# Score matmuls in runs of four in a shared ring of banks, and one reciprocal for two row sums

## The edit

- Scores are made in runs of four units (two pairs one behind the other, at every fourth slot) instead of pairs at every second slot.
- The separate score banks are gone: scores and jobs share one ring of five banks in the order in which TensorE takes them (`users`, `begin`).
- The stages of a unit have places of their own inside a group of four slots (`UNIT_AT`) instead of common lags; transposes are sorted among the jobs.
- One reciprocal inverts the row sums of two neighbouring units (`invert_sums`); the minimum and the bias of the exponential have four columns instead of two.
- `WEIGH_LAG` goes from 7 to 9, the last step does three halves of weighing, and all places of jobs and side work are new.

```diff
+UNIT_AT = [
+    (0, "max", 0), (0.5, "max", 1), (1.5, "max", 2), (1.75, "exp", 0), (2, "inverse", 1), (2.5, "add", 0),
+    (2.5, "max", 3), (2.75, "exp", 1), (2.75, "add", 1), (3.5, "exp", 2), (4, "add", 2), (4.25, "turn", 0),
+    (4.5, "inverse", 3), (4.5, "exp", 3), (5, "turn", 1), (5.25, "add", 3), (5.5, "take", 0), (6.25, "turn", 2),
+    (6.75, "take", 1), (7, "turn", 3), (7.5, "take", 2), (7.75, "take", 3)]
...
-NORM_LAG = 2
-TURN_LAG = 4
-WEIGH_LAG = 7
-LAST_WEIGH_LAG = 5
-RING = 2
-SCORE_BANKS = 3
+WEIGH_LAG = 9
+LAST_WEIGHS = ((0, 5), (2, 6), (4, 7))
+RING = 5
+SCORES_AT = (0, 0)
...
+        scores = [(slot, "score", u + head) for slot in SLOTS if layer0 for u in self.pairs[slot] for head in range(2)]
+        self.users = [j[1:] for j in sorted(scores + self.jobs, key=lambda j: (int(j[0]) if j[1] == "score" else j[0],
+                                                                               j[1] != "score"))]
+        self.place = {j: n for n, j in enumerate(self.users)}
...
+            def wait_for_reader(plan, s, user, before):
+
+                if user[0] == "score":
+                    exp_bias_written.wait(pe, s, user[1] + 1, back=before)
+                    return
+                signal, back, count = bank_read(plan, *user)
...
             def begin(plan, s, name, index):
 
-                n = plan.order[name, index] - plan.ring
+                n = plan.place[name, index] - plan.ring
...
                 elif n >= 0:
-                    signal, back, count = bank_read(plan, *plan.jobs[n][1:])
-                    signal.wait(pe, s, count, back=back)
...
+                    wait_for_reader(plan, s, plan.users[n], 0)
...
             def score_pair(s, plan, u):
...
-                exp_bias_written.wait(pe, s, u + 2 - SCORE_BANKS)
+                banks = [begin(plan, s, "score", u + head) for head in range(2)]
                 for step, (q, k) in enumerate(((q_hi, k_hi), (q_hi, k_lo), (q_lo, k_hi))):
...
             def step(s, plan):
                 for slot in SLOTS:
-                    lag = LAST_WEIGH_LAG if plan.last else WEIGH_LAG
-                    if plan.unit(slot, lag) and (slot - lag) % NT == NT - 1:
-                        back, u = plan.unit(slot, lag)
-                        weigh(s, plan, back, u // (2 * NT), u // NT % 2)
-                    if plan.layer0 and slot % 2 == 0:
-                        score_pair(s, plan, slot)
-                    if plan.unit(slot, TURN_LAG):
-                        turn(s, *plan.unit(slot, TURN_LAG))
+                    if slot in plan.weighs:
+                        back, half = plan.weighs[slot]
+                        weigh(s, plan, back, half // 2, half % 2)
+                    if plan.layer0:
+                        for u in plan.pairs[slot]:
+                            score_pair(s, plan, u)
                     for name, index in plan.slots[slot]:
-                        job(plan, s, name, index)
+                        if name == "turn":
+                            turn(s, *index)
+                        else:
+                            job(plan, s, name, index)
...
-            def invert_sum(s, back, u):
-
-                i = u % NT
+            def invert_sums(s, back, u):
+
+                pair = slice(u % NT - 1, u % NT + 1)
                 exp_written.wait(dve, s, u + 1, back=back)
-                nc.vector.reciprocal(row_inv[:, i:i + 1], row_sum[:, i:i + 1]).then_inc(inv_written.sem, 1)
+                nc.vector.reciprocal(row_inv[:, pair], row_sum[:, pair]).then_inc(inv_written.sem, 1)
```

More of the change, by code:

```diff
@@ L25 @@
 LAYER0_JOBS = [
-    (0, "value", 0), (0, "value", 1), (2.75, "value", 2), (4.5, "query", 1), (6.25, "key", 1), (7, "value", 3),
-    (8.5, "query", 2), (8.75, "key", 2), (21.5, "query", 3), (22, "key", 3)]
+    (1.25, "query", 1), (1.6, "value", 0), (1.75, "value", 1), (2.6, "value", 2), (5, "key", 1),
+    (5.75, "value", 3), (6, "query", 2), (13, "key", 2), (20.5, "query", 3), (21, "key", 3)]
 LAYER1_JOBS = [
[5 rows of a table removed]
[5 rows of a table added]
 NEXT_JOBS = [
-    (27.75, "query", 0), (28.4, "key", 0)]
+    (29.15, "query", 0), (29.9, "key", 0)]
@@ L39 @@
 LAYER0_SIDE = [
[L40 to L42 removed]
+    (1, "edge_exp", 2), (3, "edge_mask", 2), (4, "edge_sum", 2), (5, "edge_exp", 3), (6, "edge_mask", 3),
+    (9, "edge_sum", 3), (10, "keep_value", 0), (17, "head_split", 0), (26, "head_split", 1)]
 NEXT_SIDE = [
[L44 removed]
@@ L45 @@
-    (31, "edge_sum", 1), (31, "edge_mask", 0), (31, "edge_mask", 1)]
+    (25, "edge_sum", 0), (27, "x_split", 0), (27, "x_split", 1), (27, "edge_exp", 0), (28, "edge_sum", 1),
+    (30, "edge_exp", 1), (31, "edge_mask", 0), (31, "edge_mask", 1)]
 LAYER1_SIDE = [
-    (5, "head_split", 3), (7, "stats0", 0), (7, "stats0", 1), (8, "moments0", 0), (10, "normalize0", 0),
-    (17, "edge_score", 0), (17, "edge_score", 1), (17, "edge_score", 2), (17, "alpha_exp", 0),
-    (18, "alpha_exp", 1), (18, "edge_score", 3), (18, "alpha_exp", 2), (18, "alpha_exp", 3),
@@ L50 @@
-    (20, "alpha_split", 0), (20, "alpha_split", 1), (21, "alpha_split", 2), (22, "alpha_split", 3),
-    (25, "hop1_split", 0), (25, "hop1_split", 1), (28, "moments1", 0), (31, "normalize1", 0)]
+    (1, "head_split", 2), (7, "head_split", 3), (10, "stats0", 0), (11, "stats0", 1), (11, "moments0", 0),
+    (12, "normalize0", 0), (20, "edge_score", 0), (20, "edge_score", 1), (20, "edge_score", 2),
+    (21, "alpha_exp", 0), (22, "alpha_exp", 1), (22, "edge_score", 3), (22, "alpha_split", 0),
+    (22, "alpha_exp", 2), (22, "alpha_exp", 3), (23, "alpha_split", 1), (24, "alpha_split", 2),
@@ L53 @@
+    (24, "alpha_split", 3), (29, "hop1_split", 0), (29, "hop1_split", 1), (31, "normalize1", 0),
+    (31, "moments1", 0)]
 FIRST_JOBS = [
-    (0, "query", 1), (2.25, "value", 0), (3.5, "value", 1), (4, "key", 1), (4.75, "att_product", 0),
-    (5.25, "value", 2), (7, "value", 3), (12.25, "query", 2), (13.75, "key", 2), (14, "query", 3),
-    (19.25, "key", 3), (27.65, "query", 0), (29.4, "key", 0)]
+    (0, "query", 1), (1.35, "value", 0), (2.25, "value", 1), (3.75, "key", 1), (5.25, "att_product", 0),
@@ L57 @@
+    (9, "query", 2), (9, "key", 2), (9.5, "value", 2), (9.6, "value", 3), (12.35, "query", 3), (18, "key", 3),
+    (29.9, "query", 0), (30.65, "key", 0)]
 FIRST_SIDE = [
[L58 to L61, removed]
@@ new lines @@
+    (6, "setup_out", 0), (6, "edge_mask", 3), (8, "setup_hop0", 0), (9, "setup_hop12", 0), (11, "setup_hop0", 1),
+    (12, "setup_out", 1), (12, "keep_value", 0), (14, "setup_out", 2), (14, "setup_hop12", 1),
+    (15, "head_split", 0), (18, "x_split", 0), (22, "x_split", 1), (25, "head_split", 1), (27, "edge_exp", 0),
+    (28, "setup_out", 3), (30, "edge_sum", 0), (30, "edge_sum", 1), (31, "edge_mask", 0), (31, "edge_mask", 1),
+    (31, "edge_exp", 1)]
+LAST_JOBS = [
[5 rows of a table added]
+LAST_SIDE = [
+    (0, "head_split", 2), (3, "head_half", 0), (6, "head_half", 1), (6, "stats0", 0), (7, "stats0", 1),
+    (8, "moments0", 0), (8, "normalize0", 0), (10, "edge_score", 0), (12, "edge_score", 1), (15, "alpha_exp", 0),
+    (16, "alpha_exp", 1), (17, "edge_score", 2), (17, "alpha_split", 0), (17, "alpha_exp", 2),
+    (18, "edge_score", 3), (19, "alpha_split", 1), (20, "alpha_exp", 3), (20, "alpha_split", 2),
+    (21, "alpha_split", 3), (22, "hop1_split", 0), (25, "hop1_split", 1), (31, "moments1", 0),
+    (31, "normalize1", 0)]
@@ L82 @@
 WEIGHTS_SLOT = 25
-NORM_LAG = 2
-TURN_LAG = 4
-WEIGH_LAG = 7
-LAST_WEIGH_LAG = 5
-RING = 2
-SCORE_BANKS = 3
+WEIGH_LAG = 9
+LAST_WEIGHS = ((0, 5), (2, 6), (4, 7))
+RING = 5
+SCORES_AT = (0, 0)
 EARLY = 36
 LAST_RING = 6
+SIDE_BANK = 2
 X_BIAS_SLOT = 14
@@ L110, in __init__ @@
         self.layer0, self.layer1 = layer0, layer1
-        self.slots = {slot: [j[1:] for j in self.jobs if int(j[0]) == slot] for slot in SLOTS}
+        halves = [(4 * half + 3 + WEIGH_LAG, half) for half in range(8)]
+        self.weighs = {slot % 32: (slot // 32, half) for slot, half in halves if (layer1 if slot >= 32 else layer0)}
+        if last:
+            self.weighs = {slot: (1, half) for slot, half in LAST_WEIGHS}
+        self.pairs = {slot: [slot + 2 * n for n in range(2) if slot % 4 == 0 and SCORES_AT[n] == 0] +
+                            [slot for n in range(2) if slot % 4 == SCORES_AT[n] != 0] for slot in SLOTS if layer0}
+        self.units = {kind: {slot: [] for slot in SLOTS} for _, kind, _ in UNIT_AT}
+        self.turns = {slot: [] for slot in SLOTS}
+        places = sorted((4 * quad + place, kind, 4 * quad + r) for quad in range(8) for place, kind, r in UNIT_AT)
+        for back, present in ((1, layer1), (0, layer0)):
+            for place, kind, u in places:
+                if present and int(place) // 32 == back:
+                    self.units[kind][int(place) % 32].append((back, u))
+                    if kind == "turn":
+                        self.turns[int(place) % 32].append((place % 32, "turn", (back, u)))
```

(120 more changed lines are left out.)

10 lines of the change are left out of this document (1 added, 9 removed), and 20 rows, old and new, of tables (LAST_JOBS, LAYER1_JOBS).

## What the kernel has to compute

```python
# layer 0, 8 heads of 64, N = 512
q, k, v = split(x @ W_qkv)
attn = softmax(mask(q @ k.T * scale)) * 0.33
attn = attn + 0.33 * adj + 0.33 * exp(-adj)            # masked
x = layernorm(x + (attn @ v) @ W_out + b_out)
# layer 1, three hops
Xw = x @ Wv + bv
alpha = adj * exp(leaky_relu(sj + si + ab))             # from Xw and aw
T = alpha / (alpha.sum(-1) + 1e-12)
H = x @ Wk[0] + (T @ x) @ Wk[1] + (T @ T @ x) @ Wk[2] + bk.sum(0)
x = layernorm(x + relu(H))
```

## Baseline

| | before |
|---|---|
| median of three runs | 1520.49 us (1520.2 to 1521.28) |
| profiled execution, own time | 1520.15 us |
| span of the profiled execution | 1518.4 us |
| TensorE matmul busy | 1472.7 us (97%) |
| VectorE busy | 1255.4 us (83%) |
| ScalarE busy | 1077.3 us (71%) |
| GpSimd busy | 359.5 us (24%) |
| mean granted TensorE clock | 0.995 |

### Profiler output for the unedited kernel

One profiled execution on the slowest core, in us unless ns is written; L12 is line 12 of the kernel. 1 busy time (PEld: TensorE's weight loads), 2 busy tenths in 40 slices (PEclk: granted clock), 3 DMA queues, 4 the chain that ended last, 5 costly groups with the idle time before them and its releaser, 6 DMA issues.

```text
span 1518.4 us, 29684 instructions
## 1 busy us (share of the span) xinstructions
PE 1472.7 (97%) x10129; PEld 1117.0 (74%) x10129; DVE 1255.4 (83%) x3876; ACT 1077.3 (71%) x2430; POOL 359.5 (24%) x322
## 2 busy tenths in 40 slices
PE   7999999999999999999999999999999999999986
PEld 5567777777777777777777777777777777777765
DVE  7978988889798887988889798888988889788855
ACT  5768667786767868667786767868667686767733
POOL 1014113131221313113231231313212231131301
PEclk9999999999999999999999999999999999999998
DMA  4211010110102011010110102011010110100100
GB/s 155 72 44 43 29 44 29 58 43 29 58 15 72 29 57 44 29 45 29 58 43 29 51 22 73 29 54 47 29 44 29 58 43 29 45 28 29 29 15 14
DMA packets 45204, 65.35 MB, mean 43 GB/s; under 512 B 3584, under 2 KB 23680, under 8 KB 45056
## 3 DMA queue, kind: packets, MB, share of 16 engines
q1 hardware_dynamic: 45056, 63.46, 13.4%
HBM read 55.06 MB, written 8.39 MB: 42 GB/s over the span
## 4 chain that ended last, share of the span: by engine, by line
PE 54%; DVE 24%; issue 12%; ACT 8%; DMA 1%; POOL 0%; SPq 0%; ACTq 0%; DVEq 0%; POOLq 0%
PE turned_bank L706 10%; PE job_bank L514 9%; DVE probs L994 9%; PE job_bank L515 8%; PE job_bank L516 8%; PE score_bank L696 8%; PE out_bank L732 8%; ACT probs L877 2%; ACT x L852 2%; DVE y L1101 2%; DVE y L1095 2%; ACT turned L885 2%; DVE stats L1105 1%; DVE x_lo L1012 1%; DVE q_lo L1012 1%
## 5 line engine op out<-in xcount | busy, mean ns | idle before, releaser
L877 ACT ACTIVATE probs<-probs,exp_bias 128x512 f32<-128x512 f32 x512 | 372.1, 727 | 146.8 <-DVE exp_bias L977 141.9
L977 DVE CUSTOM_DVE_ANT_0 probs<-score_bank,column_bias,row_neg_scale 128x512 f32<-128x512 f32 x512 | 381.6, 745 | 82.9 <-issue 81.4
L994 DVE SCALAR_TENSOR_TENSOR probs<-probs,row_inv,edge_row 128x512 f32<-128x512 f32 x512 | 415.5, 812 | 0.0
L885 ACT ACTIVATE turned<-turned_bank 128x512 f32<-128x512 f32 x512 | 301.5, 589 | 117.9 <-PE turned_bank L706 117.7
L706 PE MATMUL turned_bank<-ident,probs 128*128 128x128 f32 x2048 | 320.8, 280 | 17.1 <-ACT turned L885 15.9
L706 PEld LDWEIGHTS turned_bank<-ident,probs 128*128 128x128 f32 x2048 | 229.3, 141 | 132.7 <-issue 96.9
L1182 POOL TENSOR_TENSOR edge_row<-edge_row,adj_row 128x512 f32<-128x512 f32 x64 | 94.7, 1481 | 509.0 <-ACT edge_row L829 509.0
L732 PE MATMUL out_bank<-turned,value 128*64 128x256 f32 x1536 | 186.9, 385 | 0.0
L732 PEld LDWEIGHTS out_bank<-turned,value 128*64 128x64 f32 x1536 | 101.7, 136 | 61.3 <-issue 10.4
L514 PE MATMUL job_bank<-hop_hi,edge_hi 128*128 128x258 f32 (+1 forms) x480 | 139.3, 290 | 0.0
L516 PE MATMUL job_bank<-hop_hi,edge_lo 128*128 128x258 f32 (+1 forms) x480 | 135.7, 283 | 0.0
(11 more groups left out here) (184 smaller groups left out, 3107.4 us busy)
## 6 DMA issues: line engine op xcount, KB each, us to landing
adj_row<-in_adj_dram SPq DMA_DIRECT2D x16, 1024.0 KB, 6.6
adj_t<-in_adj_t_dram SPq DMA_DIRECT2D x64, 256.0 KB, 2.7
x_turned<-in_x_t_dram SPq DMA_DIRECT2D x16, 512.0 KB, 4.4
mix<-in_x_dram SPq DMA_DIRECT2D x16, 512.0 KB, 3.9
out_dram<-y SPq DMA_DIRECT2D x15, 512.0 KB, 3.1
adj_t<-in_L_gnn_W_qkv_dram SPq DMA_DIRECT2D x2, 512.0 KB, 6.1
mask_in<-in_nodemask_dram SPq DMA_DIRECT2D x16, 64.0 KB, 4.2
edge<-in_L_gnn_W_qkv_dram SPq DMA_DIRECT2D x1, 512.0 KB, 8.4
```

Of the source, the lines that this page charges most:

```text
L877: nc.scalar.activation(half, half, ACT.Exp, bias=exp_bias[:, u % 2:u % 2 + 1], scale=-1.0, accum_out=row_sum[:, i:i + 1]).then_inc(exp_wri ...
L885: nc.scalar.activation(turned[:, u % 2, :, i * P:(i + 1) * P], turned_bank[u % 2][:, :].rearrange("p (j i) -> p j i", j=NT), ACT.Copy).the ...
L977: nc.vector.tensor_tensor_reduce(out=unit_probs(s, u), in0=unit_scores(s, u)[:, :], in1=column_bias[:, :], scale=row_neg_scale[:, i:i + 1] ...
L994: nc.vector.scalar_tensor_tensor(out=unit_probs(s - back, u), in0=unit_probs(s - back, u), scalar=row_inv[:, i:i + 1], in1=edge_row[:, til ...
```

## On the chip

The kernel needs nearly the same time, 0.47% less.

| | before | after |
|---|---|---|
| median | 1520.66 us (1520.2 to 1521.28, 4 runs) | 1514.57 us (1512.81 to 1515.81, 4 runs) |
| span of the profiled execution | 1518.4 us | 1512.8 us |
| TensorE matmul busy | 1472.7 us | 1437.3 us |
| VectorE busy | 1255.4 us | 1295.8 us |

The ratio is 0.9953, with a 95% interval of 0.994 to 0.9967: 6 us faster, outside the range of 1479 to 1512 us, and about a fifth of the forecast gain. By the table TensorE's busy time fell by 35.4 us, and the rest of the span, in which it stands idle, grew from 45.7 to 75.5 us.

What follows compares the result with a forecast made beforehand. TensorE was taken to bound the kernel in all but its first and last stretch. Up to 37 us from fewer score entries, less 8 us of waits and end, left 29 us off 1520.5: about 1492 us, range 1479 to 1512.

Steps and rivals of the forecast that it cites:

- TensorE sets the time, and fewer entries into the scores shorten it: TensorE's stream around score pairs: 128 fewer entries into the scores at 0.29 us each, up to 37 us gained.
- The waits were put at 8 us together with the end: New TensorE waits on VectorE over shared banks, plus one more half of weighing in the last stretch: 8 us lost.
- The joint reciprocal was called off the path: VectorE: 256 of 512 reciprocals at 154 ns go, up to 39 us, none of which bounds the time.
- The way to the slower side: Each of 128 runs makes TensorE wait 0.4 us for banks or weights, 51 us: about 1535 us; chance of slower 0.12.

## Review

### Why the forecast gain came in only by a fifth

The main cause of the measured outcome: running the scores in fours shortened TensorE's stream as forecast, but the shared ring gave it waits on VectorE in every graph, and the new places made the first graph start late. The kernel went from 1520.66 to 1514.57 us, where 1492 us was forecast. TensorE's busy time fell by 35.4 us and its idle time grew by 29.8, from 45.7 to 75.5.

- **TensorE sets the time, and fewer entries into the scores shorten it.** Right. The forecast was 0.29 us for each of 128 entries, 37 us. In the thirteen middle graphs TensorE's stream without its waits got 2.35 us shorter a graph, 0.29 for each of eight entries. With a transpose set between the two pairs again and all else as after, the kernel took 1544.43 us, 30 us more. The Trainium skill, "TensorEngine Tiling (Array Packing)", section Key Properties, says that a change of the tiling mode drains TensorE. The trace agrees: score matmuls work in tiles of 64 rows and the products and transposes around them in the full 128 x 128, and the starts are 0.09 to 0.10 us further apart ahead of the scores, in their first step and behind them, but neither between two score pairs nor from a product to a transpose, which keep the tiles as they are (0.23 us).
- **The waits were put at 8 us together with the end.** This term was mis-sized, and it is the step that failed. TensorE's idle time per graph rose from 0.84 to 2.62 us, 1.78 x 14 = 25 us over fourteen graphs, three times the 8 us and more. Two waits, one of 1.23 and one of 0.58 us in each graph, make it up. The larger: the ring hands the second `hop12` job (the product of the second and third hop) the bank of the last score of a run, and VectorE reaches that score late, after 1.45 us of waiting for ScalarE and an addition of 1.80 us. With that one minimum moved into VectorE's idle gap, the kernel took 1496.99 us, 17.6 us less, and the wait was gone. The last stretch, with one more half of weighing, took only 0.54 us more.
- **Nothing was counted for the start.** The prediction left out that the new lists also order the work ahead of the first graph. The split of the first x moved behind that of the weights, TensorE stood idle for 7.3 us and then ran under a granted clock of 0.63. With this put back alone the kernel took 1507.72 us, 6.9 us less (4.7 us by the profiled execution). With both moved it took 1491.75 us; TensorE was busy for 36.2 us less than in the kernel before and idle for 7.7 us more. So the forecast's two terms, 37 us of gain and 8 us of waits, describe the change without these two losses. That the time meets the forecast 1492 us to a quarter of a microsecond is chance, as these two moves were not part of what was forecast.
- **The joint reciprocal was called off the path.** Right for the old order and wrong for the new. In the kernel before it alone gives 1522.59 us, no gain. In the new order, a reciprocal for each unit right before its addition costs 16 us (1530.67 us), as TensorE there waits longer on what ScalarE and VectorE release; how much of it is the number of reciprocals and how much their new place was not separated. In that form the other parts together are slower than the kernel before by 0.54% (interval 0.39 to 0.69%).
- **The way to the slower side** (0.4 us of waits for each run of four, 51 us) named the right mechanism. Measured were 1.78 us a graph, 0.22 for each run of four, and they lie at two fixed places of the graph rather than behind each run.

Still open: the 0.58 us wait of the fourth `hop12` job, for the bank that the third one used, was only read in the trace and not removed. And no run moved the GpSimd operation away from the addition of 1.80 us; that it would then take 0.75 us is read from the other additions of the trace.

### What to carry to other kernels

When the engine that sets the time switches between two kinds of matmul, read the distances of the starts around the switch and count the switches: that sum held to a few per cent. But a ring shared by two kinds of work turns every late reader of one kind into a wait of the other. So before the gain is booked, list for each job the user that had its bank and when the trace shows that one read; a single late reader per graph cost about 17 us here, and moving one 0.75 us operation forward got it back. A new order also reorders the first and last stretch; read those lists on their own.

### What the runs showed of the hardware

- Entering and leaving score matmuls of 64 rows between matmuls of 128 rows costs about 0.29 us in all (0.33, 0.33 and 0.32 us between starts instead of 0.23). Putting 8 entries a graph back lengthened the stream by about 2.2 us. The step to the weighing matmuls, in tiles of 128 rows and 64 columns, also takes 0.32 us from the start of a product; the step from a product to a transpose takes 0.23:

```profile
505.52 0.39 PE L532 MATMUL job_bank<-w_hi,x_lo 128*128 128x512 f32 x1
505.75 0.60 PE L723 MATMUL turned_bank<-ident,probs 128*128 128x128 f32 x4
...
510.68 0.40 PE L532 MATMUL job_bank<-w_hi,x_lo 128*128 128x512 f32 x1
511.00 1.95 PE L748 MATMUL out_bank<-turned,value 128*64 128x256 f32 x16
```

- VectorE's addition of the edges, with two inputs in SBUF, took 1.80 us where it began 0.05 us after a GpSimd operation of 1.29 us. Of the 512 such additions in the kernel after, the 377 with no GpSimd operation beside them took 0.74 to 0.76 us, the 135 others 1.30 us on the mean. Whenever one began with over 0.3 us of a GpSimd operation still to run (121 times), it ended 0.55 us after that operation's end. The minimum over a PSUM bank kept its 745 ns with GpSimd and without. The Trainium skill, "SBUF — State Buffer", section Who interferes with whom, describes the port pair that VectorE and GpSimd share as an exclusive lock. The trace agrees: an addition that begins beside a running GpSimd operation never ends before it, and where GpSimd began 0.20 us after the addition, the addition kept its 0.75 us and the GpSimd operation took 1.70 us instead of 1.29:

```profile
184.81 0.75 DVE L1005 SCALAR_TENSOR_TENSOR probs<-probs,row_inv,edge_row 128x512 f32<-128x512 f32 x1
185.01 1.70 POOL L1191 TENSOR_TENSOR edge_row<-edge_row,adj_row 128x512 f32<-128x512 f32 x1 [4.61 <-ACT edge_row L843]
```

- So the places decide most of what the addition costs. Its mean rose from 812 ns in the kernel before to 893 in the kernel after, 81 ns x 512 = 41 us more, which takes back the 39 us that the joint reciprocal takes off VectorE. About 33 of the 41 us are added beside GpSimd: in the kernel before, 195 additions with GpSimd beside them took 0.94 us on the mean, the 317 others 0.73.
- A reciprocal of two columns takes 159 ns (the joint reciprocal alone in the kernel before) against 154 ns for one: the second is nearly free.
